# Cross-attention of a decoder layer: the low part of the context after the row products and the bias of x1 on GpSimd

## The chip, the core and the metric

The kernel runs on one core of a Trainium2 chip. The core has five engines that each take their instructions in order and meet by semaphores: TensorE (PE, with its weight loads PEld), VectorE (DVE), ScalarE (ACT), GpSimd (POOL) and SyncE (SP), which here issues the DMAs of the stage. The metric is the device time of one execution in microseconds (us); lower is better.

## The reference

Three sublayers on x of shape 16 x 256 x 256, each followed by a residual and a layer norm:

```python
x = _layernorm(x + attention(x))                     # 16 heads, rotary
x = _layernorm(x + cross_attention(x, ctx_1024))     # one head of 256
x = _layernorm(x + ffn(x))                           # 16 experts, top 2, and a shared MLP

def cross_attention(x, context):                     # D = 256
    q = x @ Wq.T + bq
    k = context @ Wk.T + bk
    v = context @ Wv.T + bv
    attn = softmax(q @ k.T / sqrt(256))
    return attn @ v
```

The change lies in the middle sublayer, which also does the end of the first (projection of the heads, residual, layer norm: x1) and hands the second's result (x2) to the router and the experts.

## The kernel before

Three blocks follow each other: self-attention, `cross_attention` (from about 403 to 647 us of the span) and the feed-forward part. `cross_attention` works on one batch of 256 rows per step, as two tiles of 128 rows. It is a hand-written software pipeline of 19 steps, i = -1 to 17 (`Pipeline(-1, 2, 14, NB + 1, ...)`): steps 2 to 13 are a loop of two steps a turn, the rest is written out. In step i, batch s = i goes through projection and first norm, batch b = i - 1 through scores, softmax and the product with V, and batch r = i - 2 through the second norm, the router's logits and the stores. Each engine has its own `step` function with a fixed order of work, and waits on semaphores inside it.

Products that need accuracy take their operands as a high part (rounded) and a low part (the value less its high part), and form three products of them. For the context, ACT makes the high part (`context_hi`, line 1013) and POOL the low part (`context_lo`, line 1287, signal `c_lo`).

- PE, in order: XQ (line 111, x1 times the folded weight, batch b), PJ (line 875, batch s), AT (transposes at line 860, batch i + 1), S2 (line 111 on `c_hl`, `xq_hl`; waits for `c_lo` of batch b), X2T (line 860; waits for `x2_done`), XV (line 111), X1T (line 860; waits for `x1_done`), P2T (line 860), LG (line 887, the router), PV2 (line 875).
- DVE, in order: x2 = PV2 times a reciprocal plus `x1b` (line 1195), its norm statistics (1108, 1113), low part of XQ (1207), x1 = PJ + `xb` (1215), its statistics, the row maxima of S2 (1222) and two small operations on them (1228, 1231), the norm of x1 as two tensor_scalar operations (1241, signal `x1_done`), low part of X2T (1104), `rec2` (1249), logits (1252), `rec` (1121), low part of X1T (1104).
- ACT: XQ's high part (1030), row sums of `x1u` (1036), norm of x2 (1041), `attT` (1046), `context_hi` (1013), x2T's high part (1055), exponentials (1063), copies of XV, P2T and X1T (1068, 1069, 1075).
- POOL, in order: `heads_normed` (1300), `norm_root(1)` (1277 to 1283), `residual` (1293), `norm_root(0)` (1278, 1280), `context_lo` (1287), `row_products` (1308, waits for `x1_done`), `with_value_bias` (1314).
- SP, in order: the loads of batch i + 2 (heads at line 806, xr at 808, then the context tile cT at 811), the store of x2 to `x_all` (836), and the two stores of its transposed parts (839).

Two waits tie SP to the rest. Ahead of the load of the context tile SP waits for the low part of the batch that used the same buffer, that is for `context_lo` of this same step, and the store of x2 is behind it in SP's order:

```python
if b.least(2):
    sp.wait_ge(c_lo, b.n - 1)                        # b = i + 2
sp.dma_start(cT[b.par][:], ...)                      # line 811
...
sp.wait_ge(x2_done, TT * r.n + TT)
sp.dma_start(x2_all[...], x2[:]).then_inc(x2_out, 16)   # line 836
```

There is one buffer `x2`, and ahead of line 1195 DVE waits until the store of the batch before has landed:

```python
if r.least(1):
    dve.wait_ge(x2_out, 16 * r.n)
```

Of the kernel before, what the change touches and what calls it, by code (L numbers as in the profile page):

```python
# [72 lines left out]
class Pipeline:  # L73
# [9 lines left out]
    def use(self, step, name):  # L83

        mine = [u for u in self.users if u[1] == self.bank[name]]
        at = [u[0] for u in mine].index(name) + 1
        upto = step.n if step.static else self.loop0
        before = sum(0 <= i + u[2] < self.count for i in range(self.first, upto) for u in mine)
        if step.static:
            return before + sum(0 <= step.n + u[2] < self.count for u in mine[:at])  # L90
        return 2 * len(mine) * step.turn + (before + (step.c - self.loop0) * len(mine) + at)
# [29 lines left out]
def apart(eng, met):  # L121


    eng.sem_inc(met, 1)
# [557 lines left out]
def cross_attention(nc, a, heads_dram, x2_all, x2T_hl, logits, ident, w_cross, places, shared):  # L682
# [11 lines left out]
    with ExitStack() as ctx:  # L694
# [573 lines left out]
        @block.gpsimd  # L1268
        def _(pool):
            def norm_root(which, b):  # L1270

                pool.wait_ge(mv_done[which], b.n + 1)
                if b.least(1):
                    pool.wait_ge(x2_done if which else x1_done, TT * b.n)
                apart(pool, met)
                if which:
                    pool.tensor_scalar(minus_mean[:], mv[:, 1, :, 0], -1.0, None, ALU.mult)
                pool.tensor_scalar(var_e[:, which], mv[:, which, :, 1], EPS, None, ALU.add).then_inc(root_steps[which], 1)
                pool.wait_ge(root_steps[which], ROOT_OPS[which] * b.n + 1)
                pool.tensor_tensor(rstd[:, which], var_e[:, which], minus_half[:], ALU.pow).then_inc(root_steps[which], 1)  # L1280
                if which:
                    pool.wait_ge(root_steps[1], ROOT_OPS[1] * b.n + 2)
                    pool.tensor_tensor(shift[:], minus_mean[:], rstd[:, 1], ALU.mult).then_inc(root_steps[1], 1)

            def context_lo(b):
                pool.wait_ge(c_hi, b.n + 1)
                pool.tensor_tensor(c_hl[b.par][:, 1], cT[b.par][:], c_hl[b.par][:, 0].bitcast(F32), ALU.subtract).then_inc(c_lo, 1)

            def residual(i, b):
                pool.wait_ge(xr_in[b.par], 16 * (b.turn + b.c // 2 + 1))  # L1290
                if b.least(1):
                    pool.wait_ge(read[bank["PJ"]], use(i, "PJ"))
                pool.tensor_tensor(xb[:], xr[b.par][:], pj_b[:].unsqueeze(1).broadcast_to([P, TT, D]), ALU.add).then_inc(xb_done, 1)

            def heads_normed(i, b):

                pool.wait_ge(rec_done, b.n + 1)
                if b.least(1):
                    pool.wait_ge(full[bank["AT"]], use(i - 1, "AT"))
                pool.tensor_tensor(att.rearrange("p t (d w) -> p t d w", w=HD), heads[b.par][:, :, 0:HD, :],  # L1300
                                   rec[:].unsqueeze(2).broadcast_to([P, TT, HD, HD]), ALU.mult).then_inc(att_done, 1)

            def row_products(i, b):

                pool.wait_ge(x1_done, TT * b.n + TT)
                if b.least(1):
                    pool.wait_ge(row_done, b.n)
                pool.tensor_tensor(x1u[:], x1[b.par][:], by_key_bias[:].unsqueeze(1).broadcast_to([P, TT, D]), ALU.mult
                                   ).then_inc(x1_taken, 1)

            def with_value_bias(i, b):
                if b.least(2):
                    pool.wait_ge(read[bank["PV2"]], use(i - 1, "PV2"))
                pool.tensor_tensor(x1b[b.par][:], x1[b.par][:], xv_b[:].unsqueeze(1).broadcast_to([P, TT, D]), ALU.add
                                   ).then_inc(x1_taken, 1)

            def step(i):
                s, r = i, i - 2
                if (i + 1).inside():
                    heads_normed(i, i + 1)  # L1320
                if r.inside():
                    norm_root(1, r)
                if i.static and i.n == -1:
                    pool.wait_ge(tables_in, 3 * 16)
                    pool.wait_ge(consts, 1)
                if (i + 1).inside():
                    residual(i, i + 1)
                if s.inside():
                    norm_root(0, s)
                    if s.static and s.n == 0:  # L1330
                        pool.wait_ge(folded, FOLDS)
                    context_lo(s)
                    row_products(i, s)
                    with_value_bias(i, s)

            pipe.steps(pool, step)


# [811 lines left out]
```

## Time and profile before

| | us |
|---|---|
| median of 3 runs | 1003.89 |
| lowest, highest | 1003.59, 1007.82 |
| profiled execution, its own time | 1004.29 |
| its span | 1002.3 |
| PE busy in the span | 842.5 (84%) |
| DVE busy | 652.5 (65%) |
| ACT busy | 473.1 (47%) |
| POOL busy | 402.4 (40%) |

The span is that of one profiled execution. Busy time says how long an engine worked, not whether the time hangs on it. A timeline row gives start, duration, engine, line and operation, the tile written and those read, shapes, the number of instructions merged, and in brackets the idle time of the engine before it with the engine and line that ended it. SPq rows are the issue of a DMA by SP; a DMA lands later.

### The profile page before, as it was taken

Reading aid. Unit: us, or ns where it says so; the run is one execution under the profiler, and the core shown is the slowest. Engines: PE = TensorE matmul, PEld = TensorE weight load, DVE = VectorE, ACT = ScalarE, POOL = GpSimd, SP = SyncE. Lnnn points to the kernel's source line nnn. Section 1 sums busy time; section 2 is a strip of 40 time slices with the busy share of each in tenths; the row PEclk is TensorE's granted clock in tenths of the full one; section 3 lists DMA queues with packets and bytes.
Section 4 is the critical chain, followed back from the end, with each engine's and each line's share of the span. In section 5 each row is a group of like instructions: output and inputs, shape, how many; then the busy total and the mean of one; then the engine's idle time right before and its main releaser. Section 6 shows DMA issues by size and latency. Waiting matters only on the chain. (4 is left out here: it accounts for less than half of the span.)

```text
span 1002.3 us, 19460 instructions
## 1 busy us (share of the span) xinstructions
PE 842.5 (84%) x6042; PEld 676.2 (67%) x6043; DVE 652.5 (65%) x1479; ACT 473.1 (47%) x1098; POOL 402.4 (40%) x421
## 2 busy tenths in 40 slices
PE   3588888888888878669999898789996999999993
PEld 2455555555555544558888887578886999988883
DVE  5266777677767740147777776586644777847776
ACT  1115666566666744025555554424533545533443
POOL 4323333344334100156677774037770000047773
PEclk8559999999999955779999999999998999999998
DMA  2778999999999831744665543245754555534642
GB/s 73 199 200 185 220 233 254 243 235 214 251 252 237 200 81 34 137 69 112 130 136 130 127 112 110 89 152 180 253 181 140 170 163 171 175 99 137 188 123 95
DMA packets 194421, 162.67 MB, mean 162 GB/s; under 512 B 82480, under 2 KB 179376, under 8 KB 191280
## 3 DMA queue, kind: packets, MB, share of 16 engines
q1 hardware_dynamic: 177712, 134.50, 52.6%
q0 software_dynamic: 6144, 16.79, 5.1%
q10 hardware_dynamic: 10496, 10.49, 3.5%
q8 instruction: 40, 0.66, 0.3%
q14 instruction: 29, 0.24, 0.1%
HBM read 81.91 MB, written 75.37 MB: 157 GB/s over the span
## 5 line engine op out<-in xcount | busy, mean ns | idle before, releaser
L598 DVE TENSOR_REDUCE neg_m<-ps_s 128x2 f32<-128x512 f32 x256 | 168.9, 687 | 41.9 <-PE ps_s L352 41.7
L488 ACT ACTIVATE probs<-ps_t 128x512 f32<-128x512 f32 x256 | 147.1, 598 | 80.3 <-PE ps_t L358 76.7
L352 PE MATMUL ps_s<-k_stack,q_stack 48*128 48x256 f32 x512 | 121.1, 342 | 51.8 <-DVE neg_m L598 40.4
L352 PEld LDWEIGHTS ps_s<-k_stack,q_stack 48*128 48x128 f32 x512 | 78.4, 200 | 109.0 <-DVE neg_m L598 54.9
L111 PE MATMUL ps_f<-w_cross,w_sgu 128*128 128x512 f32 x552 | 133.5, 391 | 0.6 <-issue 0.6
L2045 POOL DMA_INDIRECT w_gu<-expert_outputs,pos x64 | 64.8, 1012 | 154.0 <-DMA expert_outputs<-low 135.5
L358 PE MATMUL ps_t<-q_stack,k_stack 49*128 49x256 f32 x512 | 122.3, 346 | 2.5 <-ACT probs L488 2.5
L111 PEld LDWEIGHTS ps_f<-w_cross,w_sgu 128*128 128x128 f32 x552 | 100.8, 188 | 19.9 <-issue 0.7
L111 PE MATMUL ps_g<-w_qkv,x_hl 128*128 128x512 f32 (+1 forms) x384 | 90.1, 384 | 18.7 <-DVE w_qkv L524 11.4
L111 PEld LDWEIGHTS ps_g<-w_qkv,x_hl 128*128 128x128 f32 x384 | 65.6, 212 | 36.1 <-DVE w_qkv L524 11.1
L358 PEld LDWEIGHTS ps_t<-q_stack,k_stack 49*128 49x128 f32 x512 | 79.0, 202 | 7.2 <-issue 5.3
L1619 PEld LDWEIGHTS ps_f<-w_sdn,hid_hl 128*128 128x128 f32 x576 | 74.8, 191 | 12.8 <-DVE hid_hl L1903 4.7
L2034 POOL DMA_INDIRECT expert_rows<-x_all,pos x64 | 67.4, 1054 | 37.8 <-issue 19.2
L1619 PE MATMUL ps_f<-w_sdn,hid_hl 128*128 128x256 f32 x576 | 77.0, 283 | 6.5 <-DVE hid_hl L1903 5.0
L111 PE MATMUL ps_f<-w_gu,hid_hl 128*128 x474 | 78.0, 302 | 0.2 <-DVE hid_hl L1934 0.2
L374 PE MATMUL ps_o<-probs,low 128*32 128x256 f32 x1024 | 76.9, 423 | 1.2 <-ACT probs L488 1.2
L632 POOL TENSOR_TENSOR t<-t 128x512 f32<-128x512 f32 x32 | 40.7, 1271 | 91.8 <-DVE t L546 91.8
L629 POOL TENSOR_TENSOR x_hl<-xT,x_hl 128x512 fp32r<-128x512 f32 x16 | 20.7, 1295 | 114.0 <-ACT x_hl L483 114.0
L1713 ACT CAST hid_hl<-low 128x512 fp32r<-128x512 f32 x46 | 28.5, 620 | 75.7 <-DVE low L1899 75.7
L111 PEld LDWEIGHTS ps_f<-w_gu,hid_hl 128*128 128x128 f32 x474 | 63.2, 195 | 1.3 <-issue 0.6
L1300 POOL TENSOR_TENSOR att<-heads,rec 128x512 f32<-128x512 f32 x16 | 20.4, 1277 | 93.1 <-DVE rec L1121 87.5
L1899 DVE TENSOR_TENSOR low<-low,ps_f 128x512 f32<-128x512 f32 x46 | 31.5, 686 | 33.1 <-PE ps_f L111 33.1
(208 smaller groups left out, 1713.9 us busy)
## 6 DMA issues: line engine op xcount, KB each, us to landing
stacks<-q_hl SPq DMA_DIRECT2D x48, 256.0 KB, 2.8
stacks<-k_hl SPq DMA_DIRECT2D x48, 256.0 KB, 3.4
q_stack<-stacks SPq DMA_DIRECT2D x32, 384.0 KB, 6.4
k_stack<-stacks SPq DMA_DIRECT2D x32, 384.0 KB, 9.8
expert_rows<-no_rows ACTq DMA_DIRECT2D x16, 640.0 KB, 5.8
low<-expert_rows SPq DMA_DIRECT2D x79, 128.0 KB, 2.1
expert_outputs<-low SPq DMA_DIRECT2D x79, 128.0 KB, 1.8
heads_out<-o_sb SPq DMA_DIRECT2D x32, 256.0 KB, 10.0
```

The costliest lines, as they stand in the source:

```text
L111: last = pe.matmul(out, lhs(l, c), rhs(r, c), start=(n == 0), stop=(n == len(todo) - 1))
L352: by_query = pe.matmul(ps_s[n % 2][:, k * N:(k + 1) * N], q[q_rows, slab, k * P:(k + 1) * P], kk[q_rows, slab, :], start=True, stop=True)
L358: by_key = pe.matmul(ps_t[n % 2][:, k * N:(k + 1) * N], kk[k_rows, slab, k * P:(k + 1) * P], q[k_rows, slab, :], start=True, stop=True)
L374: last = pe.matmul(ps_o[g % 2][32 * j:32 * j + 32, 0:N], v_aug[b.n % VS][:, k, HALF * side + slab, :], probs[:, slot % RING, k, :], start= ...
L488: act.activation(probs[:, n % RING], ps_t[n % 2].rearrange("p (t q) -> p t q", t=TT), ACT.Exp).then_inc(exp_done, 1)
L598: dve.tensor_reduce(neg_m[c][:, :, row], ps_s[n % 2].rearrange("p (t k) -> p t k", t=TT), AX.X, ALU.max, negate=True).then_inc(max_done, 1)
L632: pool.tensor_tensor(t1[:, tile], t1[:, tile], t2[:, tile], ALU.add).then_inc(rope_b, 1)
L1619: last = pe.matmul(y_at(k.c // FC, q), hid_hl[k.c % 2][:, l, q * P:(q + 1) * P], w_sdn[:, r, f, :], start=(f == 0 and n == 0 and q % 2 == ...
L1713: act.copy(hid_hl[c % 2][:, 0], hid[c % 2][:]).then_inc(hid_hi, 1)
L1899: dve.tensor_tensor(hid[c % 2][:], hid[c % 2][:], ps_up[c % 2][:, :], ALU.mult).then_inc(hid_done, 1)
L2034: pool.indirect_dma_start(out=xs, out_offset=bass.IndirectOffsetOnAxis(ap=pos[:, k, t:t + 1], axis=0), in_=tile(t), in_offset=None).then_i ...
L2045: pool.indirect_dma_start(out=moved[t][:, k, :], out_offset=None, in_=ys, in_offset=bass.IndirectOffsetOnAxis(ap=pos[:, k, t:t + 1], axis= ...
```

## The change

In POOL's step the low part of the context is computed last, after the row products and the bias of x1. No instruction, wait or signal is added or removed.

```diff
                     norm_root(0, s)
                     if s.static and s.n == 0:
                         pool.wait_ge(folded, FOLDS)
-                    context_lo(s)
                     row_products(i, s)
                     with_value_bias(i, s)
+                    context_lo(s)
```

## Rows read from the trace of the kernel before

**Rows 1.** Busy time by stretch: PE, PEld, DVE, ACT, POOL, granted clock, DMA share.
```profile
500.00:512.00 12.00, 10.90 (x77) 9.95 (x77) 8.96 (x24) 6.62 (x19) 8.58 (x11) 1.00 0.62 133
```

**Rows 2.** Waits from 440 to 610 us: total us, times, longest us.
```profile
DVE x L1195 <- PE ps_x L875: 14.9, 14, 2.8
...
PE ps_x L860 <- DVE x L1241: 12.0, 14, 1.7
```

**Rows 3.** Timeline of PE in one step: start, us, what, idle before.
```profile
510.06 1.76 PE L111 MATMUL ps_x<-x_hl,w_cross 128*128 128x256 f32 x12
...
513.39 0.60 PE L860 MATMUL ps_x<-ident,att 128*128 128x128 f32 x4
513.74 1.66 PE L111 MATMUL ps_x<-c_hl,xq_hl 128*128 128x256 f32 x12
...
516.24 1.66 PE L111 MATMUL ps_x<-w_cross,c_hl 128*128 128x256 f32 x12
518.68 0.66 PE L860 MATMUL ps_x<-ident,x 128*128 128x128 f32 x4 [0.79 <-DVE x L1241]
...
520.50 1.97 PE L875 MATMUL ps_x<-xv,p2T 128*128 128x256 f32 x8
```

**Rows 4.** Timeline of DVE in the same step.
```profile
510.71 0.88 DVE L1195 SCALAR_TENSOR_TENSOR x<-ps_x,rec,x1b 128x256 f32<-128x256 f32 x2 [0.92 <-PE ps_x L875]
...
512.74 0.87 DVE L1207 SCALAR_TENSOR_TENSOR xq_hl<-ps_x,q_bias,xq_hl 128x256 fp32r<-128x256 f32 x2
...
515.51 0.69 DVE L1222 TENSOR_REDUCE neg_s<-ps_x 128x2 f32<-128x512 f32 x1
...
516.92 1.71 DVE L1241 TENSOR_SCALAR x<-x,mv,rstd 128x256 f32<-128x256 f32 x2 [0.21 <-POOL rstd L1280]
...
522.76 0.87 DVE L1195 SCALAR_TENSOR_TENSOR x<-ps_x,rec,x1b 128x256 f32<-128x256 f32 x2 [0.98 <-PE ps_x L875]
```

**Rows 5.** Timeline of POOL in the same step.
```profile
516.17 0.71 POOL L1280 TENSOR_TENSOR rstd<-var_e,minus_half 128x2 f32<-128x2 f32 x1
516.86 1.30 POOL L1287 TENSOR_TENSOR c_hl<-cT,c_hl 128x512 fp32r<-128x512 f32 x1
518.71 1.28 POOL L1308 TENSOR_TENSOR x1u<-x,by_key_bias 128x512 f32<-128x512 f32 x1 [0.55 <-DVE x L1241]
519.95 1.27 POOL L1314 TENSOR_TENSOR x1b<-x,xv_b 128x512 f32<-128x512 f32 x1
521.40 1.28 POOL L1300 TENSOR_TENSOR att<-heads,rec 128x512 f32<-128x512 f32 x1 [0.19 <-DVE rec L1121]
```

**Rows 6.** The norm of x1 (line 1241), and the like operation of line 2021: ns min/median/max.
```profile
L1241 DVE TENSOR_SCALAR x<-x,mv,rstd x32: 399/876/1382, 429.3 to 614.4; 128x256 f32<-128x256 f32 x32
...
L2021 DVE TENSOR_SCALAR x_all<-x_all,low x2: 406/406/406, 998.0 to 998.3; 128x256 f32<-128x256 f32 x2
```

**Rows 7.** Timeline of SP's DMA issues in the same step.
```profile
518.32 0.37 SPq L811 DMA_DIRECT2D cT<-in_ctxT  x1
518.93 0.50 SPq L836 DMA_DIRECT2D x_all<-x  x1
...
521.26 2.23 SPq L806 DMA_DIRECT2D heads<-heads_out  x2
```

**Rows 8.** The 16 stores of x2, from issue to landing.
```profile
DMA to landing us min/median/max: 2.3/2.8/2.9
```

**Rows 9.** Early steps, timeline of PE, at the low clock for 433.51 and 446.62.
```profile
433.51 2.93 PE L111 MATMUL ps_x<-x_hl,w_cross 128*128 128x256 f32 x12 [1.40 <-DVE x_hl L1104]
...
444.77 0.66 PE L860 MATMUL ps_x<-ident,x 128*128 128x128 f32 x4 [1.73 <-DVE x L1241]
...
446.62 3.52 PE L875 MATMUL ps_x<-xv,p2T 128*128 128x256 f32 x8 [0.77 <-ACT p2T L1069]
```

**Rows 10.** Stretches there: length, PE busy, granted clock, DMA share, GB/s.
```profile
445.50:446.00 0.50, 0.36 (x4) 1.00 0.73 199
...
446.50:447.00 0.50, 0.38 (x1) 0.50 1.18 141
```

## The prediction

> **What bounds the kernel now.** I first asked which engine fills the stage that the change touches. The view of busy time by stretch shows PE at work for 10.90 of 12 us, DVE for 8.96, at the full clock of 2.4 GHz (granted 1.00) [rows 1]. So PE's order of work sets the pace, and only its holes are to be had. The waits tell which holes: the largest is X1T waiting for the norm of x1 on DVE, 12.0 us in 14 steps; and DVE's x2 waits for PE's last product, 14.9 us, so that DVE follows PE there and not the other way round [rows 2]. Then one whole step in the timelines, engine by engine. A step lasts 522.76 - 510.71 = 12.05 us, from one x2 on DVE to the next [rows 4]. On PE the last hole of the step is the 0.79 us ahead of X1T [rows 3], and it ends with DVE's line 1241. On POOL the reader should see that line 1287, the operation which is moved, runs from 516.86 to 518.16, beside DVE's line 1241 from 516.92 to 518.63 [rows 4, 5]. On SP he should see that the load of the context tile is issued at 518.32, 0.16 us after that operation's end, and the store of x2 0.61 us later [rows 7]: SP was standing at its wait for `c_lo`, with the store queued behind.
>
> **The norm of x1 gets faster.** The 32 instructions of line 1241 have a median of 876 ns between 399 and 1382: in each step one takes 1.38 and the other 0.40. The same operation on the same shape takes 406 ns twice at line 2021, where POOL is idle [rows 6]. The long one ends 0.14 us after POOL's line 1287 does (516.92 + 1.38 = 518.30 against 518.16) [rows 4 to 6]. So I read it as held up by POOL's operation. After the change POOL has nothing to do at that place: it waits for `x1_done`. The pair then costs some 0.75 us (two of 0.40, started 0.07 apart less than their length) instead of 1.71: 0.96 us less per step. Between the ends, 0 (the first is slow for a reason of its own) and 0.98 (both at 399), I take 0.96, by the row of line 2021. What PE could gain of it is less: its hole ahead of X1T is 0.79, and XV, which stands in front, ends at 517.90 [rows 3].
>
> The GPSIMD Engine Reference of the Trainium skill, section 1 (Specifications), says that GpSimd shares its way into SBUF with VectorE and contends with VectorE's instructions in a 2-port mode or with two SBUF inputs; VectorE: DVE Perf Modes of the Trainium skill puts fp32 tensor_scalar from SBUF in such a mode. The trace agrees, with 1382 against 406 ns. By this rule alone the change would be a gain, which is rival 1.
>
> **POOL's own order.** `row_products` starts 0.08 us after line 1241's end, `with_value_bias` 1.24 us after it, and both come no later than before. The low part then starts 1.25 us after that and takes 1.30. So it ends 0.08 + 1.24 + 1.25 + 1.30 = 3.87 us after line 1241's end, where before it ended 0.47 us ahead of it [rows 4, 5]. `heads_normed`, the next operation (521.40 in the row), comes about 1 us later relative to line 1241. It feeds AT, which in the row starts at 513.39, against an end of 510.67 a step before (the like of 521.40 + 1.28 = 522.68, less 12.05 us): 2.7 us of cover, so this costs nothing. PE needs `c_lo` only for S2 of the next step, which starts behind AT (513.74 in its step) [rows 3], so the low part, too, has over 3 us of cover there.
>
> **SP's queue: the store of x2.** Here the moved instruction's wait counts. Behind SP's wait for `c_lo` stand the load of cT, the store of x2, two stores of x2T, and the loads of the next heads and xr [rows 7]. The loads are for two steps ahead, and heads is issued 3.1 us behind the wait's end and needed at the end of a step, so these have cover. The store of x2 has not. DVE may write the next x2 only once this store has landed. Before, it was issued at 518.93 and landed 2.8 us later [rows 7, 8], at 521.73, while DVE wrote at 522.76, held by PE: 1.03 us of cover. The store is now issued 0.16 + 0.61 us behind a low part that ends 3.87 us after line 1241. The landing is 0.77 + 2.8 = 3.57 us after the low part's end, and the cover of 1.03 us is used up by a move of 3.87 + 0.47 - 0.96 = 3.38 us.
>
> The new loop, each term a row: from DVE's x2 to the start of line 1241, 516.92 - 510.71 = 6.21 [rows 4] (statistics, two adds, S2 and its maxima on DVE, and beside it POOL's roots, all behind x2 or side by side with it); line 1241, 0.75; POOL to the low part's end, 3.87; SP and the landing, 3.57; the start of DVE, 0.05 (estimate, the usual step between two of its instructions here). The sum is 14.45 us against 12.05: **+2.4 us** a step. For the landing I take the median 2.8; with 2.3 to 2.9 [rows 8] the step is +1.9 to +2.5.
>
> How many steps pay: the wait for `c_lo` stands in front of a store in steps 2 to 13 (stores begin at step 2, context loads end with batch 15, at step 13), so 12 intervals, 12 x 2.4 = 28.8 us. Four more steps, 0, 1, 14 and 15, have the norm of x1 but no such store: they gain up to the hole ahead of X1T, 0.79 in a steady step and 1.73 in step 1 [rows 3, 9], limited by 0.96. I take 0.85 each, -3.4. So far +25.4.
>
> DMA: Bandwidth & Descriptors of the Trainium skill (Anatomy of one DMA) fits a transfer of GpSimd's queue by about 2.0 us plus its bytes over 436 GB/s, which for 256 KB is an estimate of 2.6 us; the row of this queue has 2.8, and by the page's figure the 12 steps would cost 2.4 us less in all.
>
> **TensorE's clock.** PE's order now has 12.05 us of work and small holes in a step of 14.45, and the new hole is in one place. PE runs ahead through XQ, PJ and AT while DVE waits; AT is over about when DVE starts x2. S2 then waits for line 1207, which ends 2.90 us after x2's start (513.61 - 510.71) [rows 4], so PE stands for some 3 us. In the early steps PE stood 1.73 us, worked 1.1, stood 0.77, and the granted clock went from 1.00 to 0.50 (1.2 GHz) by 446.5 [rows 9, 10]; twelve matmuls of XQ took 2.93 us there against 1.76, and PV2 3.52 against 1.97 [rows 3, 9]. If the clock falls in the new hole, S2 takes 1.17 us more. It lies on the loop (its end at 515.40 is 0.11 ahead of the maxima at 515.51, and those lead to line 1241, which has 0.21 to spare against POOL) [rows 3, 4], so it adds some 0.9 us. XV and X2T behind it have the slack of the rest. PE cannot stay at 1.2 GHz all the time: then it would have no hole. From 0 to 0.9 a step I take the middle, 0.45 x 12 = **+5**, since whether it falls depends on how the hole lies. TensorE: Matmul & The Clock Gate of the Trainium skill (Why this matters for your kernels) warns of holes of PE between bursts, after which the clock goes back to half.
>
> **Sum.** 28.8 - 3.4 + 5 = +30.4 on the profiled execution's 1004.29 is 1034.7; that execution lies 0.4 above the median of the runs. I say 1034.
>
> **Rivals.** (1) The gain survives: the store is not what DVE waits for, and PE's hole of 0.79 us ahead of X1T goes in 16 steps: -12, thus 992. It needs the store to land ahead of PV2's end. In the row PV2 is followed by x2 4.13 us after line 1241's end (522.76 - 518.63), and the store would land 7.44 after it (3.87 + 3.57): 3.3 us too late. This speaks against it, and only a mistake of mine in the order of SP, or a landing that is far shorter, would save it. Chance 0.07. (2) The norm of x1 is not faster: then the step is 14.45 + 0.96, 12 x 3.36 = 40.3, no gain in the four others, and with 5 for the clock 1049. The row of 406 ns without POOL speaks against it. Chance 0.06. (3) The clock falls in every new hole: 12 x 0.9 instead of 5, 1040; or in none: 1029. Together 0.35, inside my range. (4) Nothing to be seen: the store finds half its way, for example if the loop closed at 12.05 by chance: 1004. Chance 0.04. The forecast itself, store behind the low part with the clock between the ends, has 0.45, and what is left, 0.03, is a clock that stays low for longer stretches, at above 1052.
>
> **Range.** Low end: no clock loss (1029) and a landing of 2.3 (12 x 0.5 = 6 less), 1023, and somewhat more gain; I set 1020. High end: rival 2, 1050. A measurement of this kernel can tell about 0.5% from no change. Faster by more 0.07, within 0.04, slower by more 0.89.
>
> **What would show it.** In the profile after: line 1241 at about 0.4 us for all 32 instructions, with POOL's line 1308 next and line 1287 behind line 1314. SP's line 836 still 0.61 us behind line 811, now some 4.6 us after line 1241's end. DVE's line 1195 waits for the DMA of x_all, and no more for PE's line 875; its starts are 14.4 to 15.3 us apart in steps 3 to 14, and 11 to 12 after that. PE has a hole of some 3 us ahead of S2, none ahead of X1T. Wrong would be: steps of 11.3 us (rival 1), line 1241 still at 1.38 (rival 2), or starts 15 us and more apart with a granted clock far under 1.

## The result, and the profile after

| | before | after |
|---|---|---|
| median of 4 runs each, us | 1005.34 | 1032.18 |
| lowest to highest | 1003.59 to 1007.82 | 1022.68 to 1036.26 |
| profiled execution, its span | 1002.3 | 1030.0 |

The ratio after to before is 1.0252, with a 95% interval of 1.0177 to 1.0327: the change makes the kernel 2.5% slower. The forecast was 1034.

The runs of one kernel spread by over 1% here, so parts of the difference are better read inside one trace. I use three marks: the first idle products of the stage on PE (402.60 before, 402.51 after), the starts of DVE's x2 (line 1195), one a step, and the first memset on POOL of the block that follows (647.56 before, 674.08 after). Between the first and the last mark lie 244.96 us before and 271.57 after: +26.6 of the span's +27.7 are in this stage.

The view of waits from 440 to 640 us (total, times, longest) answers to [rows 2]:

```profile
POOL minus_mean L1277 <- DVE mv L1113: 59.4, 14, 4.8
...
DVE x L1195 <- DMA x_all<-x: 46.5, 12, 4.3
...
PE ps_x L111 <- DVE xq_hl L1207: 13.7, 5, 3.1
...
DVE x L1195 <- PE ps_x L875: 2.1, 2, 1.2
...
PE ps_x L860 <- DVE x L1241: 0.8, 1, 0.8
```

The reader should see the exchange. TensorE's wait for the norm of x1, 12.0 us before, is down to 0.8. In its place x2 on DVE waits for the store of the x2 before, `x_all`, 12 times and 46.5 us; the same line waited for PE's product before, 14.9 us. Twelve is the number of stores behind a wait for `c_lo`.

One step on DVE and POOL, in the timelines of the kernel after (start, us, what, idle before), against [rows 4, 5]:

```profile
547.95 0.88 DVE L1195 SCALAR_TENSOR_TENSOR x<-ps_x,rec,x1b 128x256 f32<-128x256 f32 x2 [4.09 <-DMA x_all<-x]
...
552.73 0.69 DVE L1222 TENSOR_REDUCE neg_s<-ps_x 128x2 f32<-128x512 f32 x1 [0.15 <-PE ps_x L111]
...
554.15 0.74 DVE L1241 TENSOR_SCALAR x<-x,mv,rstd 128x256 f32<-128x256 f32 x2 [0.22 <-POOL rstd L1280]
...
562.22 0.88 DVE L1195 SCALAR_TENSOR_TENSOR x<-ps_x,rec,x1b 128x256 f32<-128x256 f32 x2 [3.01 <-DMA x_all<-x]
```

```profile
554.96 1.30 POOL L1308 TENSOR_TENSOR x1u<-x,by_key_bias 128x512 f32<-128x512 f32 x1 [0.85 <-DVE x L1241]
556.21 1.28 POOL L1314 TENSOR_TENSOR x1b<-x,xv_b 128x512 f32<-128x512 f32 x1
557.44 1.27 POOL L1287 TENSOR_TENSOR c_hl<-cT,c_hl 128x512 fp32r<-128x512 f32 x1
558.84 1.28 POOL L1300 TENSOR_TENSOR att<-heads,rec 128x512 f32<-128x512 f32 x1
```

And SP in that step, with the landings of all 16 stores of x2 (min/median/max, us), against [rows 7, 8]:

```profile
558.87 0.37 SPq L811 DMA_DIRECT2D cT<-in_ctxT  x1
559.48 0.50 SPq L836 DMA_DIRECT2D x_all<-x  x1
...
DMA to landing us min/median/max: 2.3/2.7/2.9
```

Read as one loop: x2 at 547.95, line 1241 from 554.15 (6.20 later) to 554.89, POOL's three operations to 558.71, the load of cT at 558.87, the store at 559.48, and the next x2 2.74 us after the store's issue. That is 14.27 us where the step before took 12.05.

The norm of x1 did get faster, against [rows 6]:

```profile
L1241 DVE TENSOR_SCALAR x<-x,mv,rstd x32: 404/410/416, 429.3 to 639.4; 128x256 f32<-128x256 f32 x32
```

No instruction of the 32 takes over 416 ns. On PE the new hole stands ahead of S2, and the granted clock behind it falls, here in the timeline and in stretches of 1 us (length, PE busy, granted clock, DMA share, GB/s):

```profile
547.46 0.60 PE L860 MATMUL ps_x<-ident,att 128*128 128x128 f32 x4
550.88 1.74 PE L111 MATMUL ps_x<-c_hl,xq_hl 128*128 128x256 f32 x12 [2.82 <-issue]
...
565.29 2.40 PE L111 MATMUL ps_x<-c_hl,xq_hl 128*128 128x256 f32 x12 [1.81 <-DVE xq_hl L1207]
```

```profile
549.00:550.00 1.00, 0.00 (x0) 1.00 1.42 166
...
554.00:555.00 1.00, 1.00 (x6) 0.50 0.00 0
```

PE stood for 2.82 us, and within the next work the clock went to 0.50 (1.2 GHz). In this step S2 had been done in 1.74 us by then; in the next one it was caught and took 2.40.

### The profile page after: what moved, and what is told of

Its sections match the earlier page's. It is cut to its first block and busy times, and to the rows that moved or that the text cites. A ratio compares the mean times of both kernels' runs of the same rounds, so it can differ in the third digit from the quotient of the medians.

```text
span 1030.0 us, 19460 instructions
## 1 busy us (share of the span) xinstructions
PE 851.1 (83%) x6042; PEld 685.9 (67%) x6043; DVE 636.0 (62%) x1479; ACT 474.3 (46%) x1098; POOL 403.4 (39%) x421
## 5 line engine op out<-in xcount | busy, mean ns | idle before, releaser
L1619 PEld LDWEIGHTS ps_f<-w_sdn,hid_hl 128*128 128x128 f32 x576 | 74.8, 191 | 13.1 <-DVE hid_hl L1903 4.7
L111 PE MATMUL ps_x<-c_hl,xq_hl 128*128 128x256 f32 x192 | 33.1, 334 | 33.8 <-issue 20.1
```

The source lines that it names most:

```text
L111: last = pe.matmul(out, lhs(l, c), rhs(r, c), start=(n == 0), stop=(n == len(todo) - 1))
L1619: last = pe.matmul(y_at(k.c // FC, q), hid_hl[k.c % 2][:, l, q * P:(q + 1) * P], w_sdn[:, r, f, :], start=(f == 0 and n == 0 and q % 2 == ...
```

## Experiments

The theory is the forecast's: the late low part holds the store of x2 in SP's queue, and the single buffer x2 hands that delay to DVE. The rivals blame the late low part or `heads_normed` behind it directly, the late loads in the same queue, or the clock.

The experiments ran on two chips, with the kernel before beside them on each. On that of the first four runs it had a median of 1001.16 us, on that of the last three 1005.53. The last three are the store of x2 first, the two buffers x2 and the store ahead of the load. The column of the step is the usual distance between two starts of x2 in steps 3 to 14, that of the stage the time between the first and the last mark, both in one trace. A ratio compares a kernel with the kernel before on its own chip.

| kernel | step, us | stage, us | median, us | ratio to before (95%) |
|---|---|---|---|---|
| before | 12.05 | 245.0 | 1001.2, 1005.5 | |
| after | 14.3 (5 of 12 longer) | 271.6 | 1032.2 | 1.0252 (1.0177 to 1.0327) |
| after, all stores first | 11.16 | 230.8 | 987.7 | 0.9855 (0.9776 to 0.9934) |
| before, all stores first | 12.05 | 247.2 | 1001.0 | 0.9992 (0.9948 to 1.0035) |
| after, filler on PE | 14.34 | 267.1 | 1030.6 | 1.0291 (1.0234 to 1.0348) |
| low part one place earlier | 13.1 | 252.7 | 1008.5 | 1.0077 (1.0038 to 1.0116) |
| after, store of x2 first | 11.15 | 227.7 | 987.9 | 0.9857 (0.9774 to 0.9939) |
| after, two buffers x2 | 11.12 | 226.1 | 981.8 | 0.9814 (0.9725 to 0.9903) |
| after, store ahead of the load | 13.34 | 258.8 | 1018.2 | 1.0132 (1.0031 to 1.0233) |

### The stores ahead of the wait

The wait for `c_lo` and the load of cT are cut out of SP's `load` into a `load_context`, which is called behind the stores where there are any:

```diff
                 if (i + 2).inside():
                     load(i + 2)
+                    if not r.inside():
+                        load_context(i + 2)
...
                 if r.inside():
...
+                    if (i + 2).inside():
+                        load_context(i + 2)
```

> The changed kernel, with one thing different on SyncE: in steps 2 to 13 the store of x2 and the two stores of its transposed parts are issued ahead of the wait for the context's low part and the load of the next context tile. GpSimd's order is that of the changed kernel. Theory (the store of x2 stood behind the low part in SyncE's queue, and VectorE's line 1195 waits for its landing): the wait of line 1195 for the DMA of x_all goes, the step falls from 14.3 to 15.2 us to about 11.3, since TensorE's 0.79 us hole ahead of X1T goes as well, and the time is about 990 (1004 less 13 steps of 0.8 and the 4.6 us that the changed kernel had gained by its third step), below the kernel before. Rival A (the late low part itself, or heads_normed behind it, holds TensorE): the step stays above 14 us and the time near 1030. Rival B (the norm of x1 gives TensorE nothing once the queue is in order): 1004.

Measured: 987.7 us, steps of 11.16. DVE's x2 waits for PE's product again, for 1.0 us, and the hole ahead of X1T is gone from PE's timeline, while SP's store is issued long before the load:

```profile
506.33 1.66 PE L111 MATMUL ps_x<-w_cross,c_hl 128*128 128x256 f32 x12
507.82 0.63 PE L867 MATMUL ps_x<-ident,x 128*128 128x128 f32 x4
```

```profile
505.99 0.50 SPq L841 DMA_DIRECT2D x_all<-x  x1
508.52 0.97 SPq L844 DMA_DIRECT2D x2T_parts<-x_hl  x2
511.73 0.40 SPq L813 DMA_DIRECT2D cT<-in_ctxT  x1
```

```profile
507.01 0.74 DVE L1248 TENSOR_SCALAR x<-x,mv,rstd 128x256 f32<-128x256 f32 x2 [0.20 <-POOL rstd L1287]
...
510.28 1.29 POOL L1294 TENSOR_TENSOR c_hl<-cT,c_hl 128x512 fp32r<-128x512 f32 x1
...
511.95 0.88 DVE L1202 SCALAR_TENSOR_TENSOR x<-ps_x,rec,x1b 128x256 f32<-128x256 f32 x2 [0.98 <-PE ps_x L882]
```

POOL's order is that of the change in full, and the low part is as late in its step: it ends 3.82 us after the norm of x1 (511.57 against 507.75), as in the changed kernel. So neither it nor `heads_normed` behind it costs TensorE anything. What cost was the queue. Rivals A and B fall.

The control is the same edit on the kernel before:

> The kernel before, with the same new order on SyncE (stores of x2 and its parts ahead of the wait for the low part and the load of the next context tile). GpSimd's order is that of before, so the norm of x1 still runs beside the low part. Theory: the store had 1.03 us of cover already, TensorE's order is the bound, so nothing changes: 1004 within 3 us, steps of 12.05, line 1241 still at 1.38 us in every step. Rival (the order on SyncE is a gain by itself, for example because the loads spread otherwise over the step): several us below 1004, with steps under 12 us.

Measured: 1001.0 us, ratio 0.9992, every step 12.05. The norm of x1 (at line 1248 in this file) is still slow once a step:

```profile
L1248 DVE TENSOR_SCALAR x<-x,mv,rstd x32: 400/874/1380, 424.8 to 609.6; 128x256 f32<-128x256 f32 x32
```

The order on SP by itself is worth nothing, and the order on POOL by itself loses 2.5%. Together they gain 1.4%: each step is 0.89 us shorter than before, somewhat more than the 0.79 us hole ahead of X1T.

### Only the store of x2, and two buffers for it

Here `load_context` is called right behind the store of x2, ahead of the two stores of its parts.

> The changed kernel with only the store of x2 put ahead of the wait for the low part and the load of the context tile; the two stores of the transposed parts stay behind it. Theory (of the three stores it is x2's alone that VectorE waits for): steps of 11.2 us as with all three stores ahead, and a time within 3 us of it, about 988. Rival (the stores of the transposed parts, which ScalarE's line 1055 waits for and which would now land some 8.2 us after the norm of x1, become the next wait): steps of 11.4 to 12, and ScalarE or TensorE waiting for the DMA of x2T_parts; 990 to 1000.

Measured: 987.9 us, steps of 11.15, and no wait for the transposed parts in the view of waits. The store of x2 alone was the matter; the rival price of the parts isn't there.

The next kernel leaves SP's order as the change has it and takes away what makes DVE wait for the store:

```diff
-        x2 = sb("x2", [TT, D])
+        x2 = [sb(f"x2_{p}", [TT, D]) for p in range(2)]
...
-                        dve.wait_ge(x2_out, 16 * r.n)
+                        dve.wait_ge(x2_out[r.par], 16 * (r.turn + r.c // 2 + 1))
```

The semaphore is counted up by 16 once at the start, hence the + 1.

> The changed kernel with two buffers for x2 instead of one, used in turn, so that VectorE's line 1195 waits for the store of two batches ago. SyncE's order is that of the changed kernel: the stores are as late as there, behind the low part. Theory (it is the reuse of the one buffer that makes the late store cost anything): the wait for the DMA of x_all goes although the store stays late, the step is 11.2 to 11.5 us, the time about 988 to 992. Rival (the late queue on SyncE costs by itself, by late loads of the heads or late stores of the transposed parts): steps stay over 12 us, with a wait for heads or x2T_parts in the place of that for x_all.

Measured: 981.8 us, steps of 11.08 to 11.16. Here the store still goes out behind the low part, and even behind DVE's next x2:

```profile
504.68 0.37 SPq L811 DMA_DIRECT2D cT<-in_ctxT  x1
505.29 0.50 SPq L836 DMA_DIRECT2D x_all<-x  x1
```

```profile
504.89 0.87 DVE L1198 SCALAR_TENSOR_TENSOR x<-ps_x,rec,x1b 128x256 f32<-128x256 f32 x2 [0.99 <-PE ps_x L878]
```

So a late queue on SP, with its late loads of heads and late stores of the parts, costs nothing in the step. It takes both the late store and the one buffer. Two ways of breaking the loop, by order and by buffer, give the same step. The time lies under the 988 to 992 that I had expected, and the traces show only a part of that: the way to the first x2 is the shortest of all here, 42.1 us against 43.3 in the kernel with the store of x2 first. The kernel before with two buffers was not run; its x2 has no wait for the store that a second buffer could take away.

### The terms of the loop

If the loop is what the forecast says, each term must come out of the step one for one. First a GpSimd operation less between the norm of x1 and the low part's end:

```diff
                     row_products(i, s)
-                    with_value_bias(i, s)
                     context_lo(s)
+                    with_value_bias(i, s)
```

> The low part stands between the row products and the bias of x1, one place ahead of where the change puts it. SyncE's order is untouched. Theory (the loop is norm of x1, GpSimd up to the low part's end, SyncE, landing): the loop is shorter by one GpSimd operation, 1.25 us, so the step is about 13.05 to 13.1, TensorE's hole ahead of S2 is about 1.7 us and its clock falls less often; twelve steps give 12 x 1.25 = 15 and the clock 1 to 3 more: 1014 to 1018. Rival (the loss is a matter of the bias of x1 or of heads_normed coming in another order): no such proportion, near 1004 or near 1030.

Measured: steps of 12.96 to 13.32, on average 13.13 (157.52 us for twelve), 1.2 us less than the undisturbed 14.34: the term holds. The wait is the same one, smaller (the view of waits is that of 470 to 600 us here), and the clock never left 1.00 from 460 to 600 us, with a hole of 1.72 us ahead of S2:

```profile
DVE x L1195 <- DMA x_all<-x: 28.8, 10, 3.0
...
554.94 1.68 PE L111 MATMUL ps_x<-c_hl,xq_hl 128*128 128x256 f32 x12 [1.72 <-DVE xq_hl L1207]
...
460.00:600.00 140.00, 116.55 (x814) 105.94 (x812) 85.86 (x250) 72.20 (x197) 90.67 (x119) 1.00 0.57 120
```

The total of 1008.5 lies under the 1014 to 1018 that I had set. The steps are as expected. I had started from 1004, where the kernel before took 1001.2 on this chip, and had left out the gain outside the twelve steps. The stage is 7.7 us longer than before, and the medians differ by 7.4.

Then the load of cT taken out from between, 0.61 us of SP's time:

```diff
+                    if (i + 2).inside():
+                        sp.wait_ge(c_lo, i.n + 1)
                     sp.wait_ge(x2_done, TT * r.n + TT)
                     sp.dma_start(x2_all[...], x2[:]).then_inc(x2_out, 16)
+                    if (i + 2).inside():
+                        load_context(i + 2)
```

> The changed kernel with the store of x2 and the load of the context tile exchanged on SyncE, both still behind the wait for the low part. Theory (each term between the norm of x1 and the landing of x2 lies on the loop): the store is issued 0.16 us after the low part's end instead of 0.77, so an undisturbed step goes from 14.3 to 13.7 us; 12 x 0.6 gives 7 us less than the changed kernel's time. Rival (the landing is fixed by something else, such as the transfers of the loads around it, and not by the issue): steps stay at 14.3.

Measured: 1018.2 us, usual steps of 13.34, not 13.7, and one of 14.36, in which the clock fell and S2 took 2.87 us. The sign and the mechanism are right, the size is 1.0 us and not 0.6, and the time is 14 us under the changed kernel's, where I had expected 7 (medians of different sets of runs). The other 0.4 is in the landing:

```profile
DMA to landing us min/median/max: 2.3/2.4/2.4
```

In the kernel after, the twelve stores that stand behind a load of cT (issued from 457 to 618 us) have 2.7 to 2.9 with a median of 2.8, and the four without one have 2.3; the 2.7 above is the median of all 16. So here a store issued behind that load lands 0.4 us later than one issued in front of it.

```profile
L836 SPq DMA_DIRECT2D x_all<-x x12: 496/498/558, 457.4 to 618.0; - x12
...
DMA to landing us min/median/max: 2.7/2.8/2.9
```

### The clock

```diff
                 if b.inside():
+                    if i.least(3) and (not i.static or i.n < NB - 1):
+                        fill(i, "S2")
+                        idle_products(pe, ps[bank["S2"]], shared.w_sgu, 8)
                     pe.wait_ge(c_lo, b.n + 1)
```

> The changed kernel, with 8 products of 512 columns that nobody reads put on TensorE in steps 3 to 14 ahead of S2 (into S2's own bank), where TensorE stands idle for some 3 us. At 2.4 GHz they take about 1.9 us, so they end before line 1207 does. Theory (the granted clock falls in 7 to 8 of the twelve new holes, or just behind them, and this costs 0.3 to 0.9 us in a step in which it does; in the changed kernel's trace the twelve steps sum to 175.1 us against 171.6 for twelve of the undisturbed 14.3): the clock stays at 1.00 in all twelve, every step is 14.2 to 14.4, and the time falls by 3 to 4 us to about 1028. Rival (the clock costs nothing on the loop, the long steps have another cause, such as a slower landing): steps of 14.6 to 15.2 are still there, at a clock of 1.00.

The products also ran in step 2, where there is no hole, and that step took 15.94 us. The other eleven sum to 157.83 us, 14.35 on average; the same eleven of the kernel after sum to 160.71. The clock stands at 1.00 in this stretch, where the kernel after has 0.92 in the same one:

```profile
462.00:610.00 148.00, 132.66 (x871) 118.06 (x870) 79.75 (x233) 68.32 (x186) 87.55 (x112) 1.00 0.51 112
```

```profile
462.00:610.00 148.00, 119.13 (x765) 110.37 (x766) 80.58 (x236) 68.17 (x180) 86.25 (x113) 0.92 0.50 109
```

All long steps are gone, so the clock had made them: 2.9 us over eleven steps. The total time, 1030.6 on a chip where the kernel before took 1001.2, can't show 3 us. That part of the expectation is not decided by the times.

## Why the prediction was right

**The bound and the gain.** TensorE set the pace with a hole ahead of X1T, and the norm of x1 was held up beside POOL's operation: 1.71 us before, 0.74 after, 0.75 forecast. With POOL's order of before it is at 1380 ns once a step also where SP's order is changed, and in all seven kernels with the low part behind the row products no instruction takes over 417 ns. That it is the low part's running beside it is shown. Why it holds DVE up, the shared way into SBUF of the GPSIMD Engine Reference of the Trainium skill (section 1), is only in agreement with this; no run here used another operation in its place.

**The store behind the low part.** Every term of the step was in the rows, and the undisturbed step came out at 14.34 against 14.45. What differs is mostly the landing: 2.74 with the start of DVE, where I had 2.85. The forecast's sign hung on this step alone, and three kernels show it: breaking the loop by order or by buffer turns the loss of 2.5% into a gain of 1.4 to 1.9%, and taking one GpSimd operation out of it shortens the step by that operation. Rival 1 (the gain survives, 992) is thus the kernel with the queue put right, not this one. Rival 2 (no faster norm) falls with line 1241 at 410 ns.

**The count.** Twelve waits for the DMA of x_all, as forecast. Twelve steps less disturbance: 12 x (14.34 - 12.03) = 27.7 us, against 28.8. (12.03 is 144.31 us over twelve steps before.)

**The clock.** It fell in 7 of the 12 steps. Five of these are longer, by 0.3 to 0.9 us, and in the two others (14.27 and 14.23 us) S2 was done or nearly so (1.74 and 1.86 us). The sum over twelve is 175.14 - 172.1 = 3.0 us. I had taken 5: half the steps at 0.9 was about right for how often, and too much for what one costs, since the fall mostly catches only a part of S2. Rival 3 in its two pure forms, each hole or none, is not what happened. Two more falls I had not counted. In step 14 S2 took 2.88 us, and interval 13 is 11.65 us, against 10.84 or 10.85 in the three other kernels with the late store and one buffer, in which the clock stayed at 1.00 there. In step 16 PE has a hole of 1.95 us in both kernels, and after it the clock fell in the kernel after (the second line) and not before (the first):

```profile
622.02 1.65 PE L111 MATMUL ps_x<-c_hl,xq_hl 128*128 128x256 f32 x12 [1.95 <-issue]
```

```profile
646.98 2.18 PE L111 MATMUL ps_x<-c_hl,xq_hl 128*128 128x256 f32 x12 [1.95 <-issue]
```

That interval is 14.79 us against 13.24, where I had said 11 to 12 for all after step 14. In the kernel with the store ahead of the load the clock fell there too, and it is 14.80.

**The steps outside.** I had taken 0.85 us for each of steps 0, 1, 14 and 15, -3.4. Measured: from the stage's first mark to the first x2, 47.88 us before and 43.36 after, -4.5; intervals 13 and 14 of 11.65 and 11.00 us against 11.95 and 11.96, -1.3, with some 0.8 lost again to the fall in step 14. The head gained more than two shorter norms can give (1.9), and the rest is the clock again: from 430 to 460 us it averaged 0.78 before and 0.90 after. PJ of one step took 3.52 us before (the first line) and 2.36 after, and PV2 3.52 before [rows 9] and 1.97 after (the last line), 2.7 us together:

```profile
436.24 3.52 PE L875 MATMUL ps_x<-w_pj,attT 128*128 128x256 f32 x8
```

```profile
435.29 2.36 PE L875 MATMUL ps_x<-w_pj,attT 128*128 128x256 f32 x8
...
443.57 1.97 PE L875 MATMUL ps_x<-xv,p2T 128*128 128x256 f32 x8 [0.77 <-ACT p2T L1069]
```

How much of that the change causes is not settled, since the head varies: 47.9 and 50.1 us in the two kernels with POOL's old order, 42.1 to 46.2 in the seven with the low part behind the row products. All seven are shorter, by 1.7 us at least.

Summed: 27.7 + 3.0 - 4.5 - 1.3 + 1.6 = +26.5 (26.6 measured), from the stage's first mark to the last x2, and nothing is lost behind that (15.62 us to the last mark before, 15.63 after). The forecast was 28.8 + 5 - 3.4 = +30.4. The loop was 1.1 us too high, the clock in the twelve steps 2.0 too high and the gain outside them 2.4 too small, and the 1.6 of step 16 was missing: the sum is 4 us too high. The forecast of 1034 lies closer to the 1032.2 than that by luck, since the median before came out at 1005.3 with its fourth run, and the forecast had started from 1003.9. The change of the medians is +26.8.

## What to carry to other kernels

When an operation moves, follow its semaphore to every queue that waits on it, the DMA queue above all, and then list what is issued behind that wait; here an engine's operation that nobody needed soon held up a store that was not its own. Price such a store to its landing, and against the next writer of its buffer, not against its reader. And where a move brings a gain and a loss by two different mechanisms, look for the edit that takes the loss away: the store's place in the queue or a second buffer here, which makes the move worth 1.4 to 1.9% in place of -2.5%.

## What was not expected of the hardware

A 256 KB store to DRAM takes 2.8 us from issue to landing when a 256 KB load was issued 0.61 us ahead of it on the same queue (the twelve of the kernel after), and 2.4 us when that load comes behind it (the kernel with the store ahead of the load). It took 2.3 us in all 16 cases of the kernel with all stores first, and 3.1 in the median with the store of x2 alone first, where it can follow the load of xr directly (511.24 against 510.06 us for their issues). The fit of DMA: Bandwidth & Descriptors of the Trainium skill (Anatomy of one DMA), made for GpSimd's queue, gives an estimate of 2.6 us for all of them.

TensorE's clock fell behind holes ahead of S2 of 1.81 to 3.03 us in seven steps of the kernel after, and not behind holes of 1.61 to 3.08 us in four others of the same loop. With the low part one place earlier the holes were 1.55 to 1.82 us, and it never fell in the loop; with the store ahead of the load it fell three times in the loop, behind holes of 1.89, 1.90 and 2.02 us. So the length of the hole alone does not tell here whether the clock falls. A fall costs only what of the bounding product it catches: 0.3 to 0.9 us in five of the twelve steps, nothing to be seen in two, and 1.6 us in step 16.
